# Attention output as probabilities times x1, with Wv multiplied behind, two batches side by side in TensorE's array

## The chip, the cores and the metric

The kernel runs on one core of one Trainium2 chip. The metric is the device time of one execution in microseconds (us), lower is better.

## The reference, cut to what matters

The input x is (32 batches, 256 frames, 64 channels), float32. A tokenizer (max over neighbours, blur of three taps, max over pairs) leaves h of (32, 128, 64). Then comes causal attention with one head, and a feed-forward part of eight experts of which each token uses two:

```python
h = tok(x)                                     # (32, 128, 64)
xn = layernorm(h)
Q, K, V = xn @ Wq + bq, xn @ Wk + bk, xn @ Wv + bv
h = h + softmax(causal(Q @ K.T / 8)) @ V       # the attention part
h = h + moe(layernorm(h))                      # router, top 2 of 8, gelu experts 64 -> 128 -> 64
```

The rows of the softmax sum to one, so P @ (x1 Wv + bv) is the same as (P @ x1) Wv + bv, where x1 is the normalised h.

## The kernel before, in words

The tokens of one batch (128) lie on the 128 partitions. A tile is four batches (J = 4, index j; j = 2 s + i), and there are eight tiles. All matrices of the layer are float32; a matrix product of float32 stands in the trace as two passes of TensorE, so `x8` on a row of the trace means four products. The experts' first product (`up`) is written as two products of a split weight, each one pass.

A tile goes through these stages. GpSimd and VectorE compute the moments, and GpSimd (`scale_1`) writes the normalised x1 to `xh1`, laid out as (tokens, i, s, channel). TensorE transposes it (`turn_x1`, L936), two batches at a time: the channels of batch s = 0 lie on partitions 0 to 63, those of s = 1 on 64 to 127. ScalarE copies the result to `x1t` (L453), with a one added. `project` multiplies it by the block matrix of Wq Wk (u, L943) and by the block matrix of Wv (v, L945). ScalarE copies u (`take_u`), VectorE mostly copies v (`take_v`, L608) to `v_sb`, which has a 65th column of ones for the row sums. `score` (L955) makes the scores, `smallest` (VectorE, L618) masks them and finds the row minimum, `exps` (ScalarE, L441) makes the probabilities, `turn_probs` (L963) transposes them, `take_probs` (ScalarE, L459) copies them. `attend` (L975) multiplies the probabilities of each batch by v with the 65th column, into the PSUM bank `mixed`. `residual` (VectorE) takes the reciprocal of the sums (L625) and adds the attention output to h (L628). `moments_2`, `turn_spread_2` (GpSimd, L357) and `scale_2` normalise again, `turn_x2` transposes, `logits` (L987), `rank`, `choose` and `weigh` are the router, `turn_w` (L999) transposes the weights of the experts, and a DMA by way of DRAM spreads them. `up(r, e)` (L902, L903) and the GELU (ScalarE, L481) make the hidden layer of expert e in two PSUM banks; `down(d, q)` (L916) multiplies a pair of experts, one in each half of the array's columns (128 rows, 64 columns), into `expert[q % 2]`; `combine(d, q)` (VectorE, L704) weighs the result and empties that bank, so `down(d, 3)` waits for `combine(d, 1)`. GpSimd adds the pairs up, `close` (L1010) transposes the sum, `finish` (VectorE) adds it to h.

The order of every engine is written out by hand. The loop `step(k)` runs for k = 3 to 7, with five tiles in flight: p = k is projected and scored, t = k - 1 is attended, r = k - 2 is in `up`, d = k - 3 in `down`, o = k - 4 is closed. TensorE's order in a step is: down(d,0), down(d,1), logits(r), up(r,0), turn_x1(p), up(r,1), turn_probs(t), project(p), close(o), attend(t), down(d,2), up(r,2), up(r,3), score(p), turn_w(r), up(r,4), up(r,5), down(d,3), up(r,6), up(r,7), turn_x2(t). For k = 3, down(d,0) and down(d,1) stand behind the attention. ScalarE's order is: take_x2(r), exps(t), take_x1(p), take_probs(t), GELUs 0 and 1, tanh for the router, take_u(p), GELUs 2 to 7, with a table load ahead of the Exps and one ahead of the first GELU. VectorE's order is: moments_1(p+1), rank(r), variance_1, choose(r), combine(d,0), take_v(p), finish(o), residual(t), weigh(r), moments_2(t), combine(d,1), take_w(r), scale_2(t), combine(d,2), combine(d,3), smallest(p). GpSimd's is: add_last(o), scale_1(p+1), turn_spread_2(t), add_first(d), add_third(d). In front of the loop and behind it the same functions are called in orders of their own, mixed in front with the blur products (`blur_even`, `blur_odd_first`, `blur_odd_rest`) of the tokenizer. Every wait is a semaphore with a constant count.

## Time and profile before

| | us |
|---|---|
| median of 3 runs (139.06 to 139.4) | 139.11 |
| the profiled execution, as a whole | 139.29 |
| its span, first to last instruction | 137.5 |
| TensorE busy (PE) | 127.6 (93%) |
| VectorE busy (DVE) | 106.4 (77%) |
| ScalarE busy (ACT) | 86.4 (63%) |
| GpSimd busy (POOL) | 56.6 (41%) |
| TensorE's granted clock, mean, as a share of 2.4 GHz | 0.996 |

PE stands for TensorE's products and PEld for its weight loads, which overlap them. A row of the timeline gives the start and the length in us, the engine, the line of the kernel, what is written and read, the shapes, and how many operations are merged (x4); in brackets is the idle time ahead of it and what ended that. The end of a product is modelled: it holds the time until the last result is there, so the distance from one start to the next, not the length, is what a product costs TensorE.

### The profile page before, as it was taken

What the parts mean: (1) busy time and instruction counts of PE and PEld (TensorE: products, weight loads), DVE (VectorE), ACT (ScalarE), POOL (GpSimd) and SP (SyncE); (2) the same over time, 40 slices, a digit from 0 to 9 for tenths busy, and PEclk for the clock granted to TensorE, in tenths of its full rate; (3) what the DMA queues carried; (4) which work ended last, traced back from release to release, by engine and by line L of the source; (5) the groups of instructions that cost most, each with busy time, mean ns of one, the idle gap of its engine ahead of it and who ended that gap; (6) DMA issues with size and microseconds to landing.
All of it is one profiled execution on the core that took longest, in us unless ns stands there. A gap on an engine that the chain in (4) does not pass through costs nothing.

```text
span 137.5 us, 2550 instructions
## 1 busy us (share of the span) xinstructions
PE 127.6 (93%) x664; PEld 75.6 (55%) x664; DVE 106.4 (77%) x534; ACT 86.4 (63%) x157; POOL 56.6 (41%) x64
## 2 busy tenths in 40 slices
PE   6997999668799999999999999999999899979992
PEld 2474555246467554774486559545754555433462
DVE  3279888999968789598889979994987678674581
ACT  4012462539569775987898599779977895816300
POOL 3002632050263339522980595256027305443770
PEclk9999999999999999999999999999999999999998
DMA  3999600000038003810571094118204900865702
GB/s 72 331 207 396 247 5 0 0 5 0 0 114 198 2 10 114 191 38 5 156 159 38 5 217 88 41 35 232 48 1 118 226 6 12 200 148 161 182 5 76
DMA packets 9166, 14.05 MB, mean 102 GB/s; under 512 B 960, under 2 KB 3520, under 8 KB 9152
## 3 DMA queue, kind: packets, MB, share of 16 engines
q1 hardware_dynamic: 8432, 13.12, 35.5%
q10 hardware_dynamic: 720, 0.77, 2.3%
q8 instruction: 6, 0.10, 0.3%
q14 instruction: 8, 0.07, 0.2%
HBM read 12.70 MB, written 1.18 MB: 101 GB/s over the span
## 4 chain that ended last, share of the span: by engine, by line
PE 68%; issue 3%; DVE 3%; POOL 1%; ACT 1%; DVEq 0%; POOLq 0%
PE expert L916 20%; PE hidden L902 12%; PE hidden L903 9%; PE mixed L975 4%; PE scores L955 3%; PE mixed L987 3%; PE turned L928 2%; PE turned L963 2%; PE scores L943 2%; PE scores L945 2%; PE turned L1010 1%; PE scores L916 1%; PE mixed L1010 1%; PE turned L999 1%; PE scores L936 1%
## 5 line engine op out<-in xcount | busy, mean ns | idle before, releaser
L481 ACT ACTIVATE g_sb<-hidden,b_f 128x512 f32<-128x512 f32 x64 | 40.6, 685 | 19.1 <-PE hidden L903 19.0
L916 PE MATMUL expert<-g_sb,w_b 128*64 128x512 f32 x120 | 30.4, 610 | 0.5 <-DVE yw L704 0.5
L902 PE MATMUL hidden<-x2t,w_hi 128*128 128x512 f32 x64 | 29.0, 454 | 0.6 <-ACT g_sb L481 0.4
L903 PE MATMUL hidden<-x2t,w_lo 128*128 128x512 f32 x64 | 25.2, 394 | 0.0
L704 DVE SCALAR_TENSOR_TENSOR yw<-expert,w_b,w_bc 128x512 f32<-128x512 f32 x30 | 22.0, 747 | 3.8 <-PE expert L916 3.5
L357 POOL TENSOR_TENSOR rstd<-ve,minus_half 128x4 f32<-128x4 f32 x8 | 8.1, 1010 | 33.4 <-DVE ve L643 33.4
L902 PEld LDWEIGHTS hidden<-x2t,w_hi 128*128 128x128 f32 x64 | 12.1, 189 | 14.9 <-issue 13.7
L375 POOL TENSOR_TENSOR y<-yw 128x512 f32<-128x512 f32 x8 | 10.3, 1287 | 10.2 <-DVE split L654 8.3
L337 POOL TENSOR_TENSOR rstd<-ve,minus_half 128x4 f32<-128x4 f32 x8 | 8.1, 1014 | 11.2 <-DVE ve L602 11.2
L903 PEld LDWEIGHTS hidden<-x2t,w_lo 128*128 128x128 f32 x64 | 12.1, 190 | 0.8
L916 PEld LDWEIGHTS expert<-g_sb,w_b 128*64 128x64 f32 x120 | 6.8, 135 | 10.3 <-issue 7.1
L441 ACT ACTIVATE probs<-masked,least 128x128 f32<-128x128 f32 x32 | 10.2, 390 | 2.5 <-DVE least L618 2.4
L380 POOL TENSOR_TENSOR y<-y,yw 128x512 f32<-128x512 f32 x8 | 10.2, 1279 | 3.6 <-DVE yw L704 2.7
L387 POOL TENSOR_TENSOR y_sum<-y,yw 128x512 f32<-128x512 f32 x7 | 8.9, 1270 | 3.7 <-DVE yw L704 2.9
L975 PE MATMUL mixed<-v_sb,probs_t 128*128 128x65 f32 x64 | 8.3, 273 | 2.0 <-DVE lg L661 1.3
L343 POOL TENSOR_TENSOR centred<-h_all,mom 128x256 f32<-128x256 f32 x7 | 4.3, 617 | 13.0 <-DVE mom L595 13.0
L975 PEld LDWEIGHTS mixed<-v_sb,probs_t 128*128 128x128 f32 x64 | 7.8, 191 | 3.1 <-ACT probs_t L459 3.1
L481 ACT ACT_TABLE_LOAD x7 | 9.0, 1283 | 0.4 <-DVE b_f L810 0.3
L569 DVE TENSOR_TENSOR y_all<-x_sb 128x1024 f32<-128x1024 f32 (+1 forms) x5 | 5.4, 1073 | 4.0 <-DMA x_sb<-in_x 4.0
L441 ACT ACT_TABLE_LOAD x6 | 7.7, 1283 | 0.1
L618 DVE CUSTOM_DVE_ANT_0 masked<-scores,mask 128x128 f32<-128x128 f32 x32 | 7.3, 285 | 0.4 <-PE scores L955 0.4
L987 PEld LDWEIGHTS mixed<-wr_hl,x2t 128*128 128x128 f32 x32 | 4.3, 190 | 5.8 <-issue 4.3
(143 smaller groups left out, 222.3 us busy)
## 6 DMA issues: line engine op xcount, KB each, us to landing
w_bc<-w_dram SPq DMA_DIRECT2D x30, 256.0 KB, 4.7
x_sb<-in_x SPq DMA_DIRECT2D x3, 768.0 KB, 7.7
out<-h_all SPq DMA_DIRECT2D x7, 128.0 KB, 1.9
x_sb<-in_x SPq DMA_DIRECT2D x2, 384.0 KB, 5.0
w_bc<-w_dram ACTq DMA_DIRECT2D x2, 256.0 KB, 5.1
w_cols_sb<-in_w_cols SPq DMA_DIRECT2D x1, 260.0 KB, 9.8
w_b<-in_w SPq DMA_DIRECT2D x1, 258.0 KB, 9.5
w_sb<-in_w SPq DMA_DIRECT2D x1, 256.0 KB, 6.2
```

The source lines that it names most:

```text
L337: nc.gpsimd.tensor_tensor(rstd1[n % 2][:], ve1[:], minus_half[:], ALU.pow).then_inc(rstd1_ready, 1)
L375: nc.gpsimd.tensor_tensor(y01[:], yw[0][:], yw[1][:], ALU.add).then_inc(sum_step, 1)
L380: nc.gpsimd.tensor_tensor(y012[:], y01[:], yw[2][:], ALU.add).then_inc(sum_step, 1)
L387: nc.gpsimd.tensor_tensor(y_sum[:], y012[:], yw[3][:], ALU.add).then_inc(sum_step, 1)
L441: nc.scalar.activation(probs[:, j], masked[:, j], ACT.Exp, bias=least[t % 2][:, j:j + 1], scale=-1.0).then_inc(probs_ready, 1)
L481: nc.scalar.activation(g_sb[r % 2][e][:], hidden[e % 2][:], ACT.Gelu, bias=b1_f[:, e:e + 1]).then_inc(g_ready, 1)
L704: V.scalar_tensor_tensor(out=yw[q][:], in0=pair_bank(d, q), scalar=b2_sb[:, q:q + 1], in1=w_bc[d % 2][:, q], op0=ALU.add, op1=ALU.mult).th ...
L902: MM(hidden[e % 2][:], w1_hi[:, e], x2t[r % 2][:], start=True, stop=False)
L903: MM(hidden[e % 2][:], w1_lo[:, e], x2t[r % 2][:], start=False, stop=True).then_inc(hidden_done, 1)
L916: last = MM(pair_bank(d, q)[half * C:(half + 1) * C], w2_sb[:, 2 * q + half], g_sb[d % 2][2 * q + half][:], start=True, stop=True)
L975: last = MM(mixed[:, j * T:j * T + C + 1], probs_t[:, j], v_sb[t % 2][:, j], start=True, stop=True)
L987: last = MM(mixed[:, j * T:j * T + 2 * E], x2t[r % 2][:, j * T:(j + 1) * T], wr_hl[:].rearrange("p s e -> p (s e)"), start=True, stop=True)
```

## The change

The product for v leaves `project`, and with it `take_v`, `v_sb` and their semaphores. In place of `attend` stand two steps. `gather(t)` multiplies, for each batch, x1 (the 64 columns of `xh1`, as stationary operand) by the transposed probabilities (128 columns, moving); the batches s = 0 and s = 1 of a pair i write to partitions 0 to 63 and 64 to 127 of the same columns of `mixed`, each with its half of the array's columns. `take_att(t)` copies the 128x256 result to `att_sb` (VectorE; for tile 0 ScalarE), and `attend(t)` multiplies it by the block matrix of Wv, with the shape that the product for v had. The row sums no longer come from a 65th column but from the Exps' `accum_out`, and their reciprocal is taken ahead of the wait for `attend`. bv no longer goes into Wv; GpSimd adds it to h in place (`add_bias`), behind each `scale_1`. `xh1` has three buffers, since `gather` reads it later.

In the loop, `gather` takes the place of `attend`, and `attend` stands behind `down(d, 2)` (for k = 3 behind `down(d, 0)` and `down(d, 1)`). On VectorE `take_v(p)` ahead of `finish(o)` is gone and `take_att(t)` stands behind it. In front of the loop `attend(0)` stands behind `blur_odd_rest(2)` and `attend(1)` behind `up(0, 2)`; behind the loop `attend(LAST)` stands behind `down(LAST - 2, 2)`.

```diff
 centred1 = sb("centred1", [P, J, C])
-xh1 = [sb(f"xh1_{i}", [P, 2, 2, C]) for i in range(2)]
+xh1 = [sb(f"xh1_{i}", [P, 2, 2, C]) for i in range(3)]
 x1t = sb("x1t", [P, 2 * T])
 ut = sb("ut", [P, 2 * T])
-v_sb = [sb(f"v_sb{i}", [P, J, C + 1]) for i in range(2)]
+
+att_sb = sb("att_sb", [P, 2 * T])
 least = [sb(f"least{i}", [P, J]) for i in range(2)]
...
 probs_t = sb("probs_t", [P, J, T])
+sums = [sb(f"sums{i}", [P, J]) for i in range(2)]
 rsum = sb("rsum", [P, J])
...
         pool.wait_ge(rstd1_ready, n + 1)
-        if n >= 2:
-            pool.wait_ge(x1_turned, n - 1)
-        nc.gpsimd.tensor_tensor(xh1[n % 2][:].rearrange("p i s c -> p s i c"),
+        if n >= 3:
+            pool.wait_ge(x1_turned, n - 2)
+            pool.wait_ge(gathered, n - 2)
+        nc.gpsimd.tensor_tensor(xh1[n % 3][:].rearrange("p i s c -> p s i c"),
                                 centred1[:].rearrange("p (s i) c -> p s i c", s=2),
...
+
+    def add_bias(n):
+        pool.wait_ge(rows_in, 16)
+        pool.wait_ge(xh1_ready, n + 1)
+        nc.gpsimd.tensor_tensor(batches(h_all, n), batches(h_all, n), bv_sb.unsqueeze(1).to_broadcast([P, J, C]),
+                                ALU.add).then_inc(biased, 1)
...
     scale_1(1)
+    add_bias(0)
+    add_bias(1)
...
             scale_1(p + 1)
+            add_bias(p + 1)
         turn_spread_2(t)
...
             nc.scalar.activation(probs[:, j], masked[:, j], ACT.Exp, bias=least[t % 2][:, j:j + 1],
-                                 scale=-1.0).then_inc(probs_ready, 1)
+                                 scale=-1.0, accum_out=sums[t % 2][:, j:j + 1]).then_inc(probs_ready, 1)
...
         if t >= 1:
-            act.wait_ge(attn_done, t)
+            act.wait_ge(gathered, t)
         nc.scalar.activation(probs_t[:].rearrange("p j t -> p (j t)"), turned[:], ACT.Copy).then_inc(probs_t_ready, 1)
-    def take_v(p):
-        act.wait_ge(v_done, p + 1)
-        if p >= 2:
-            act.wait_ge(attn_done, p - 1)
-        nc.scalar.activation(v_sb[p % 2][:, :, 0:C].rearrange("p (s i) c -> p i s c", s=2),
-                             scores[:, 1, 2 * T:4 * T].rearrange("p (i s c) -> p i s c", i=2, s=2),
-                             ACT.Copy).then_inc(v_ready, 1)
+    def take_att(t):
+        act.wait_ge(gathered, t + 1)
+        nc.scalar.activation(att_sb[:], mixed[:, 2 * T:4 * T], ACT.Copy).then_inc(att_ready, 1)
...
-    def take_v(p):
-        dve.wait_ge(v_done, p + 1)
-        if p >= 2:
-            dve.wait_ge(attn_done, p - 1)
-        V.tensor_copy(v_sb[p % 2][:, :, 0:C].rearrange("p (s i) c -> p i s c", s=2),
-                      scores[:, 1, 2 * T:4 * T].rearrange("p (i s c) -> p i s c", i=2, s=2)).then_inc(v_ready, 1)
+    def take_att(t):
+        dve.wait_ge(gathered, t + 1)
+        if t >= 1:
+            dve.wait_ge(attn_done, t)
+        V.tensor_copy(att_sb[:], mixed[:, 2 * T:4 * T]).then_inc(att_ready, 1)
...
     def residual(t):
+        dve.wait_ge(probs_ready, J * (t + 1))
+        V.reciprocal(rsum[:], sums[t % 2][:]).then_inc(rsum_ready, 1)
+        dve.wait_ge(rsum_ready, t + 1)
+        dve.wait_ge(biased, t + 1)
         dve.wait_ge(attn_done, t + 1)
-        V.reciprocal(rsum[:], mixed[:].rearrange("p (j c) -> p j c", j=J)[:, :, C]).then_inc(rsum_ready, 1)
-        dve.wait_ge(rsum_ready, t + 1)
         for j in range(J):
-            last = V.scalar_tensor_tensor(out=h2_all[:, J * t + j], in0=mixed[:, j * T:j * T + C],
+            last = V.scalar_tensor_tensor(out=h2_all[:, J * t + j], in0=mixed[:, j % 2 * T + j // 2 * C:j % 2 * T + (j // 2 + 1) * C],
                                           scalar=rsum[:, j:j + 1], in1=h_all[:, J * t + j],
...
             combine(d, 0)
-        take_v(p)
         if live(o):
             finish(o)
+        take_att(t)
         residual(t)
...
     V.tensor_scalar(wqk_t[:, 2], mixed[0:C, 2 * C:3 * C], bqk_c[:, 1:2], None, ALU.add).then_inc(wqk_t_ready, 1)
-    dve.wait_ge(rows_in, 16)
     for half in (slice(0, C), slice(C, P)):
-        last = V.scalar_tensor_tensor(out=wuv[half, 1, half], in0=bv_sb[half], scalar=1.0 / C,
-                                      in1=mixed[half, 3 * C:4 * C], op0=ALU.mult, op1=ALU.add)
+        last = V.tensor_copy(wuv[half, 1, half], mixed[half, 3 * C:4 * C])
     last.then_inc(attn_w_ready, 1)
...
     choose(0)
+    take_att(1)
     residual(1)
...
     take_w(0)
-    take_v(2)
     moments_1(3)
...
             pe.wait_ge(least_ready, TILES)
-            pe.wait_ge(v_ready, TILES)
         elif PAIRS * d + q >= 2:
...
         MM(scores[:, 0, 0:2 * T], wuv[:, 0], x1t[:], start=True, stop=True).then_inc(u_done, 1)
-        for i in range(2):
-            last = MM(scores[:, 1, (2 + i) * T:(3 + i) * T], x1t[:, i * T:(i + 1) * T], wuv[:, 1], start=True, stop=True)
-        last.then_inc(v_done, 1)
...
         pe.wait_ge(u_ready, p + 1)
-        pe.wait_ge(v_ready, p + 1)
         for i in range(2):
...
-    def attend(t):
+
+    def gather(t):
         pe.wait_ge(probs_t_ready, t + 1)
-        pe.wait_ge(v_ready, t + 1)
         if t == 0:
...
             pe.wait_ge(lg_ready, t)
-        for j in range(J):
-            last = MM(mixed[:, j * T:j * T + C + 1], probs_t[:, j], v_sb[t % 2][:, j], start=True, stop=True)
+        for i in range(2):
+            for s in range(2):
+                last = MM(mixed[s * C:(s + 1) * C, (2 + i) * T:(3 + i) * T], xh1[t % 3][:, i, s], probs_t[:, 2 * s + i],
+                          start=True, stop=True)
+        last.then_inc(gathered, 1)
+
+    def attend(t):
+        pe.wait_ge(att_ready, t + 1)
+        for i in range(2):
+            last = MM(mixed[:, i * T:(i + 1) * T], att_sb[:, i * T:(i + 1) * T], wuv[:, 1], start=True, stop=True)
         last.then_inc(attn_done, 1)
...
             close(o)
-        attend(t)
+        gather(t)
         if d == 0:
...
             down(d, 2)
+        attend(t)
         up(r, 2)
...
     blur_odd_first(2)
+    gather(0)
+    blur_odd_rest(2)
     attend(0)
-    blur_odd_rest(2)
     project(1)
...
     turn_probs(1)
-    attend(1)
+    gather(1)
     turn_x1(2)
     up(0, 2)
+    attend(1)
     up(0, 3)
...
     turn_probs(LAST)
+    gather(LAST)
+    down(LAST - 2, 2)
     attend(LAST)
-    down(LAST - 2, 2)
     up(LAST - 1, 2)
```

## Rows read from the trace of the kernel before

**Rows 1.** Page of the profile: the chain that ended last, shares of the span by engine.
```profile
PE 68%; issue 3%; DVE 3%; POOL 1%; ACT 1%; DVEq 0%; POOLq 0%
```

**Rows 2.** One step by stretch: length, busy PE, PEld, DVE, ACT, POOL; clock, DMA.
```profile
65.07:70.63 5.56, 5.56 (x32) 3.48 (x31) 4.58 (x34) 4.68 (x9) 4.64 (x5) 1.00 0.72 175
70.63:77.91 7.28, 7.28 (x46) 4.50 (x44) 6.71 (x29) 6.05 (x10) 2.41 (x3) 1.00 0.13 35
```

**Rows 3.** Timeline (start us, us, engine, line), TensorE from the projection to the next `up`.
```profile
70.63 0.66 PE L943 MATMUL scores<-x1t,wuv 128*128 128x256 f32 x2
...
71.12 0.61 PE L945 MATMUL scores<-wuv,x1t 128*128 128x128 f32 x4
...
71.57 0.63 PE L1010 MATMUL turned<-ident,y_sum 128*128 128x128 f32 x4
...
72.04 1.00 PE L975 MATMUL mixed<-v_sb,probs_t 128*128 128x65 f32 x8
...
72.97 1.08 PE L916 MATMUL expert<-g_sb,w_b 128*64 128x512 f32 x4
...
73.98 0.50 PE L902 MATMUL hidden<-x2t,w_hi 128*128 128x512 f32 x1
```

**Rows 4.** Timeline, ScalarE from the last GELUs to the copy of x1.
```profile
65.83 1.27 ACT L481 ACTIVATE g_sb<-hidden,b_f 128x512 f32<-128x512 f32 x2 [0.86 <-PE hidden L903]
...
67.60 1.28 ACT L441 ACT_TABLE_LOAD   x1
...
68.89 1.28 ACT L441 ACTIVATE probs<-masked,least 128x128 f32<-128x128 f32 x4
...
70.08 0.45 ACT L453 ACTIVATE x1t<-scores,one 128x256 f32<-128x256 f32 x1
```

**Rows 5.** Timeline, VectorE around the residual, and `down(d, 3)` on TensorE.
```profile
71.77 0.42 DVE L608 COPY v_sb<-scores 128x256 f32<-128x256 f32 x1
...
73.30 0.86 DVE L628 SCALAR_TENSOR_TENSOR h_all<-mixed,rsum,h_all 128x64 f32<-128x64 f32 x4
...
75.66 0.75 DVE L704 SCALAR_TENSOR_TENSOR yw<-expert,w_b,w_bc 128x512 f32<-128x512 f32 x1
...
76.90 1.08 PE L916 MATMUL expert<-g_sb,w_b 128*64 128x512 f32 x4
```

**Rows 6.** Timeline, accumulator reads on VectorE, and a short ACTIVATE with its follower.
```profile
66.65 0.08 DVE L618 DVE_READ_ACCUMULATOR2_ANT least<- 128x1 f32 x1
66.65 0.29 DVE L618 CUSTOM_DVE_ANT_0 masked<-scores,mask 128x128 f32<-128x128 f32 x1
...
73.90 0.21 ACT L485 ACTIVATE tanh_gap<-gap 128x8 f32<-128x8 f32 x1
...
74.00 0.38 ACT L473 ACTIVATE ut<-scores 128x256 f32<-128x256 f32 x1
```

**Rows 7.** Page, costliest groups: two GpSimd operations.
```profile
L357 POOL TENSOR_TENSOR rstd<-ve,minus_half 128x4 f32<-128x4 f32 x8 | 8.1, 1010 | 33.4 <-DVE ve L643 33.4
...
L343 POOL TENSOR_TENSOR centred<-h_all,mom 128x256 f32<-128x256 f32 x7 | 4.3, 617 | 13.0 <-DVE mom L595 13.0
```

**Rows 8.** Timeline, tile 1 ahead of the loop.
```profile
32.36 0.86 DVE L628 SCALAR_TENSOR_TENSOR h_all<-mixed,rsum,h_all 128x64 f32<-128x64 f32 x4
...
32.61 0.47 PE L902 MATMUL hidden<-x2t,w_hi 128*128 128x512 f32 x1 [0.43 <-ACT g_sb L481]
...
35.51 0.28 PE L999 MATMUL turned<-ident,w_sb 128*32 128x128 f32 x1
...
37.47 0.38 PE L955 MATMUL scores<-x1t,ut 64*128 64x128 f32 x2 [0.69 <-DVE v_sb L608]
```

**Rows 9.** Timeline, the last tile, behind the loop.
```profile
109.78 1.11 PE L975 MATMUL mixed<-v_sb,probs_t 128*128 128x65 f32 x8 [0.69 <-ACT probs_t L459]
...
113.44 0.75 DVE L704 SCALAR_TENSOR_TENSOR yw<-expert,w_b,w_bc 128x512 f32<-128x512 f32 x1
...
117.63 0.61 PE L987 MATMUL mixed<-wr_hl,x2t 128*128 128x16 f32 x4 [0.22 <-ACT x2t L446]
```

More of the change, by code:

```diff
@@ L402, in _ @@
             turn_spread_2(1)
+            add_bias(2)
             scale_1(3)
+            add_bias(3)
             for k in range(3, TILES):
@@ L512, in _ @@
             take_x1(1)
+            take_att(0)
             take_u(1)
-            take_v(1)
             exps(1)
@@ L562, in _ @@
                 V.memset(iota[:, e:e + 1], float(e))
-            for i in range(2):
-                V.memset(v_sb[i][:, :, C:C + 1], 1.0)
             def pool_pairs(g):
@@ L789, in take_w1_rest @@
                                 ALU.subtract).then_inc(ffn_w_ready, 1)
-            take_v(0)
             pool_pairs(2)
@@ L829, in _ @@
             combine(LAST - 2, 0)
+            take_att(LAST)
             residual(LAST)
@@ L935, in turn_x1 @@
                 for i in range(2):
-                    last = nc.tensor.transpose(scores[:, 1, i * T:(i + 1) * T], xh1[p % 2][:, i].rearrange("p s c -> p (s c)"), ident[:])
+                    last = nc.tensor.transpose(scores[:, 1, i * T:(i + 1) * T], xh1[p % 3][:, i].rearrange("p s c -> p (s c)"), ident[:])
                 last.then_inc(x1_turned, 1)
```

7 lines of the change are left out of this document (4 added, 3 removed).

## The prediction

> **What bounds the kernel now.** I read the chain of the page first: TensorE carries 68% of the span on the path to the end, every other engine 3% or less [rows 1]. The view by stretches then shows what this means inside the loop (`step(k)`, five times, k = 3 to 7). One step takes 5.56 + 7.28 = 12.84 us and TensorE is busy through all of it, at full clock [rows 2]. The reader should see two halves: from the last pair of `up` (its sixth expert) to the projection of x1 (`project`, L943), and from there to the next such `up`. Attention stands in the second half: projections at 70.63 and 71.12, closing transposes at 71.57, the attention product at 72.04, `down` at 72.97, `up` at 73.98 [rows 3].
>
> Then I asked how much slack the other engines have in that step, because a saving on TensorE counts only as far as they can follow.
> ScalarE has none in the first half: GELUs 6 and 7 start as their product ends (65.83), then come the copy of x2, a table load at 67.60, four Exps at 68.89 and the copy of x1 at 70.08, which ends at 70.53, 0.10 before `project` starts [rows 3, 4]. TensorE's own work reaches `project` at the same moment, so the two chains tie; I take 0.05 us of slack, as the weights of `project` are loaded ahead of it.
> VectorE has some in the second half: attention is done at 73.04, the residual's four operations start at 73.30 (a reciprocal lies between), and `combine(d, 1)` behind them and `moments_2` ends at 75.66 + 0.75 = 76.41, while `down(d, 3)`, which overwrites the bank that it empties, starts at 76.90 [rows 3, 5]. That is 0.49 of slack.
>
> **TensorE, per tile.** Removed: the product for v, 71.57 - 71.12 = 0.45, and the old attention product, 72.97 - 72.04 = 0.93. The latter has 65 columns but eight weight loads of 128, 0.116 each, no faster than the 0.11 that a pass of 128 columns takes on L945: it is bound by loading [rows 3]. Added: `attend`, of the shape of the v product, 0.45; and `gather`, eight passes of 128 columns with 64-column weights, in two halves of the array. `down` shows what halves do: its four passes stand in 1.01 for start to start, although each is 512 columns long (four times the 0.11 of 128 columns, so 1.76 in a row) [rows 3]. So two passes run at a time and `gather` costs between 4 x 0.11 = 0.44 and 8 x 0.11 = 0.88; I take 0.50, near the lower end, as `down` has this form. Net: 0.45 + 0.93 - 0.45 - 0.50 = 0.43 less in a tile; counting the wait for `take_att` below, 0.40.
>
> `take_att` (VectorE) replaces `take_v`: the same 128x256 copy, 0.42 [rows 5]. It is queued behind `finish`, so it ends about 0.95 after `gather`, under the 1.01 of `down(d, 2)`, which stands between `gather` and `attend` [rows 3]. If that cover were gone, it would cost 0.6. I count 0.03.
>
> **The residual comes later.** Count from `project` (p0 = 70.63). Before, attention is done at p0 + 2.41. After: 0.49 (u) + 0.47 (close) + 0.50 (`gather`) + 1.01 (`down`) + 0.03 + 0.60 (`attend` to its last result, by L945) = p0 + 3.10 [rows 3]. The reciprocal has left the path: the residual starts at p0 + 3.15 instead of 73.30 - 70.63 = 2.67. From there to the end of `combine(d, 1)` VectorE needs 76.41 - 73.30 = 3.11, unchanged [rows 5]: p0 + 6.26. TensorE, 0.40 ahead, wants `down(d, 3)` at 76.90 - 70.63 - 0.40 = p0 + 5.87, and gets it at p0 + 6.32 with the signal: it waits 0.45. The saving of 0.40 is thus given back 3 us later, and the second half ends 0.05 later than before. `weigh` and its transpose, and `scale_2` with the transpose of x2, stand behind the same residual; both keep a few tenths of slack.
>
> **Row sums on ScalarE.** `accum_out` needs a read of the accumulator behind each Exp, which no row of this kernel shows on ScalarE. On VectorE it is an instruction of its own, 0.08 long, and the next operation starts with it (both at 66.65): hidden [rows 6]. On ScalarE the shortest ACTIVATE lasts 0.21, and its follower starts 0.10 later [rows 6]. So a read takes between 0 (as on VectorE) and 0.21 (nothing overlaps it). I take 0.10, the step between two short ones: 0.40 for four. The four Exps end 0.40 later, the copy of x1 too, and behind it `project`; with 0.05 of slack, 0.35 per step. The first half has no other work to give: what TensorE gained was in the other half. So the step becomes 12.84 + 0.05 + 0.35 = 13.24.
> The Trainium skill's page "VectorE: DVE Perf Modes", section "Two Vector instructions with no wait between them", says that an operation that also writes its accumulator out is two instructions; rows 6 agree for VectorE, and no row here shows ScalarE.
>
> **Costs taken as nothing.** `add_bias` on GpSimd (one 128x256 operation, 0.62) goes ahead of `turn_spread_2`, where GpSimd waits 33.4 us over eight tiles, 4.2 each [rows 7]; without that wait it would cost its 0.62 on the way to x2. The third `xh1`, the memsets, the copy that takes the place of the bias product on Wv, and the wait on `rows_in` (moved behind) are off the path.
>
> **Ahead of the loop.** Tile 0: the v product is gone ahead of `score(0)` and `take_v(0)` from VectorE's queue, 0.45 earlier; `attend(0)` stands behind a blur product, which gives about that back to the residual. Zero, plus 0.40 for Exps each of which is awaited. Tile 1: `attend(1)` now stands behind `up(0, 2)`, which waits for the first GELU until 32.61. It ends near 33.76, the residual starts at 33.80 instead of 32.36: 1.44 late. The transpose of the weights waits for VectorE at 35.51 already, so TensorE is 1.44 late there; it wins back the wait for v_sb (0.69) that `score(2)` had at 37.47 [rows 8]. Its Exps have room. Some 0.1 of products is saved besides: 0.60. Together 1.0.
>
> **Behind the loop (tile 7).** TensorE idles 0.69 for the probabilities [rows 9], so Exps add 0.40 and the shorter products save nothing. Attention is done 0.50 + 1.01 + 0.60 - 1.11 = 1.0 later, the residual 0.8; `combine` at 113.44 and x2 follow it, and about half is slack: 0.40 on `logits(LAST)` at 117.63, from which router, spread and the rest follow [rows 9]. Between 0 and 0.8. Together 0.80.
>
> **Sum.** 1.0 + 5 x 0.40 + 0.80 = 3.8 us. The profiled execution took 139.29 (span 137.5, 1.8 around it); the median of the three runs is 139.11. So 142.9.
>
> **A rule against the change.** Rows first: `up` behind `down` starts 0.15 later than four passes of two abreast would allow (1.01 against 0.86) [rows 3]. The Trainium skill's page "TensorEngine Tiling (Array Packing)", section "Key Properties", says that a change of tiling mode drains the engine; that is in accord. In a step `gather` stands right beside `down(d, 2)`, so the number of changes is the same; tiles 0 and 1 get one more pair each. By the rule the sum would be 0.2 to 0.4 more.
>
> **Rivals.**
> (1) TensorE stays the bound, faster than before: the two waits that I add in a step (0.45 ahead of `down(d, 3)`, 0.35 ahead of `project`) are mostly not there, because the reads are hidden as on VectorE and `combine(d, 1)` comes in time. Then five steps save 0.40 each: -2.0, with 0.6 and 0.3 outside the loop -1.1: 138.0. It decides from the point where both waits together take under 0.40 a step. For it speaks a TensorE without gaps; against it, slack of only 0.49 and 0.05.
> (2) Reads hidden, `combine` late: 0.60 + 5 x 0.05 + 0.40 = 1.2: 140.3.
> (3) Each read drains ScalarE, 0.21: 1.2 + 7 x 0.84 = 7.1, less the slack, 146.0.
> (4) The halves don't overlap in `gather`, that is, the change doesn't do what it says: 0.4 more in seven tiles on top of the forecast, 145.7. `down` speaks against it.
>
> **How the numbers follow.** Forecast 0.45, rival 1 0.16, rival 2 0.17, rival 3 0.12, rival 4 0.10. A measurement here tells 0.3% (0.4 us) from no change. Faster 0.15 and same 0.05 (rival 1 and its neighbourhood), slower 0.80. The range leaves out half of rival 1 and the upper half of rivals 3 and 4: 138.6 to 146.0.
>
> **What would show it.** In the trace of the changed kernel: a new kind of row on ScalarE behind each Exp, its share of the distance between Exps against 0.10; `project` directly behind the end of the copy of x1; `down(d, 3)` waiting for `combine(d, 1)` by some 0.4; `gather` to `down` 0.5; a residual 3.15 after `project`; steps of 13.2 us. If the steps are 12.4, rival 1 is right; if ScalarE's first half is unchanged, my price of the reads is wrong.

## The result, and the profile after

| | before | after |
|---|---|---|
| median of the runs (us) | 139.25 (139.06 to 139.8, 4 runs) | 146.47 (146.12 to 147.15, 4 runs) |
| profiled execution / its span (us) | 139.29 / 137.5 | 146.19 / 144.3 |
| TensorE busy (us, share) | 127.6, 93% | 129.2, 90% |
| ratio, 95% | | 1.052 (1.048 to 1.057) |

The kernel became slower by 7.2 us. The forecast had been 142.9 in a range of 138.6 to 146.0: the sign was right, the rise was nearly twice the 3.8 us of the sum, and the time lies 0.5 us above the range.

The page of the changed kernel, the chain that ended last (shares of the span by engine), answers to [rows 1].
```profile
PE 58%; DVE 25%; ACT 9%; issue 6%; DVEq 0%; ACTq 0%
```
TensorE fell from 68% of the path to 58%, VectorE rose from 3% to 25%, and ScalarE from 1% to 9%. The bound has gone from one engine to chains that pass through three.

Step 5 of the loop in the view by stretches (length, busy PE, PEld, DVE, ACT, POOL; clock, DMA), cut at the same two places as [rows 2]: the last pair of `up`, the projection, the next such `up`.
```profile
68.36:74.25 5.89, 5.86 (x32) 3.48 (x30) 5.22 (x37) 5.05 (x13) 4.78 (x5) 1.00 0.71 171
74.25:82.05 7.80, 7.15 (x43) 3.91 (x43) 6.06 (x26) 6.04 (x10) 3.02 (x4) 1.00 0.10 28
```
The first half is 0.33 longer (5.56 before), the second 0.52 (7.28 before), and there TensorE now has 0.65 us without a row.

Timeline of TensorE in that second half (start us, us, engine, line, tile; in brackets the idle time before and what ended it), which answers to [rows 3] and to the last row of [rows 5]. L952 is `project`, L1023 `close`, L981 `gather`, L988 `attend`, L925 `down`, L912 `up`.
```profile
74.25 0.70 PE L952 MATMUL scores<-x1t,wuv 128*128 128x256 f32 x2
75.00 0.63 PE L1023 MATMUL turned<-ident,y_sum 128*128 128x128 f32 x4
75.56 0.66 PE L981 MATMUL mixed<-probs_t,xh 128*64 128x128 f32 x8
76.05 1.03 PE L925 MATMUL expert<-g_sb,w_b 128*64 128x512 f32 x4
77.01 0.71 PE L988 MATMUL mixed<-wuv,att_sb 128*128 128x128 f32 x4
77.47 0.48 PE L912 MATMUL hidden<-x2t,w_hi 128*128 128x512 f32 x1
...
81.04 1.08 PE L925 MATMUL expert<-g_sb,w_b 128*64 128x512 f32 x4 [0.60 <-DVE yw L715]
```
The weight loads of the same passes (PEld), where a stop shows that a matmul's row covers:
```profile
74.25 0.30 PEld L952 LDWEIGHTS scores<-x1t,wuv 128*128 128x128 f32 x2 [0.22 <-ACT x1t L469]
74.97 0.42 PEld L1023 LDWEIGHTS turned<-ident,y_sum 128*128 128x128 f32 x4 [0.42 <-issue]
75.56 0.42 PEld L981 LDWEIGHTS mixed<-probs_t,xh 128*64 128x64 f32 x8 [0.17 <-issue]
...
77.00 0.52 PEld L988 LDWEIGHTS mixed<-wuv,att_sb 128*128 128x128 f32 x4 [0.81 <-DVE att_sb L618]
```
The reader should see the starts: `close` 0.75 behind `project`, though the one product left between them (u) needs 0.49 [rows 3]; `gather` costs 0.49 (75.56 to 76.05); `down(d, 3)` at 81.04 waits 0.60 for VectorE's `combine(d, 1)`.

Timeline of ScalarE, which answers to [rows 4]:
```profile
70.90 1.28 ACT L457 ACT_TABLE_LOAD   x1
72.19 0.40 ACT L457 ACTIVATE probs<-masked,least 128x128 f32<-128x128 f32 x1
72.50 0.19 ACT L457 ACTIVATION_READ_ACCUMULATOR probs<-masked,least 128x1 f32 x1
72.59 0.39 ACT L457 ACTIVATE probs<-masked,least 128x128 f32<-128x128 f32 x1
...
73.65 0.19 ACT L457 ACTIVATION_READ_ACCUMULATOR probs<-masked,least 128x1 f32 x1
73.75 0.45 ACT L469 ACTIVATE x1t<-scores,one 128x256 f32<-128x256 f32 x1
74.26 0.60 ACT L475 ACTIVATE probs_t<-turned 128x512 f32<-128x512 f32 x1
```
There is a read of the accumulator, 0.19 long, behind each Exp (two of the four pairs are left out here). From the first Exp to the copy of x1 it is 73.75 - 72.19 = 1.56 instead of 70.08 - 68.89 = 1.19 [rows 4]: 0.37 for four, 0.09 each. The copy of the probabilities, which `close` waits for, ends at 74.86.

Timeline of VectorE, which answers to [rows 5]:
```profile
76.47 0.42 DVE L618 COPY att_sb<-mixed 128x256 f32<-128x256 f32 x1
...
77.86 0.86 DVE L639 SCALAR_TENSOR_TENSOR h_all<-mixed,rsum,h_all 128x64 f32<-128x64 f32 x4 [0.89 <-PE mixed L988]
...
80.15 0.75 DVE L715 SCALAR_TENSOR_TENSOR yw<-expert,w_b,w_bc 128x512 f32<-128x512 f32 x1
```
The residual starts 77.86 - 74.25 = 3.61 behind `project`; it was 2.67, and 3.15 was forecast.

**Where the 6.8 us of span lie.** I set the starts of the router's product `logits` against each other (40.90 and 42.70 for tile 1, 68.49 and 71.79 for tile 3, and so on to 117.63 and 124.39 for the last): the changed kernel is 0.33 late at tile 0, 1.80 at tile 1, 2.45 at tile 2, then 0.85 later with each step (3.30, 4.15, 5.01, 5.87), 6.76 at the last. So 1.8 ahead of the loop, 4.1 in its five periods (0.65 in the first, 0.85 in each of the others) and 0.9 behind it, where the sum had 1.0, 2.0 and 0.8.

### The profile page after: what moved, and what is told of

It is laid out like the page before. It is cut to its first block, busy times and chain, and to the rows that moved or that the text cites. A ratio compares the mean times of both kernels' runs of the same rounds, so it can differ in the third digit from the quotient of the medians.

```text
span 144.3 us, 2601 instructions
## 1 busy us (share of the span) xinstructions
PE 129.2 (90%) x664; PEld 72.1 (50%) x664; DVE 106.1 (74%) x532; ACT 89.6 (62%) x189; POOL 64.1 (44%) x72
## 3 DMA queue, kind: packets, MB, share of 16 engines
q1 hardware_dynamic: 8432, 13.12, 34.0%
## 4 chain that ended last, share of the span: by engine, by line
PE 58%; DVE 25%; ACT 9%; issue 6%; DVEq 0%; ACTq 0%
PE expert L925 18%; PE hidden L912 7%; PE hidden L913 5%; DVE h_all L639 4%; DVE yw L715 4%; PE mixed L988 4%; PE turned L870 4%; ACT probs L457 3%; DVE stats L647 3%; PE mixed L981 3%; PE scores L952 2%; PE turned L968 2%; DVE mom L651 2%; DVE y_all L579 2%; PE mixed L1000 2%
## 5 line engine op out<-in xcount | busy, mean ns | idle before, releaser
L925 PE MATMUL expert<-g_sb,w_b 128*64 128x512 f32 x120 | 30.1, 603 | 3.6 <-DVE yw L715 3.6
L912 PE MATMUL hidden<-x2t,w_hi 128*128 128x512 f32 x64 | 29.4, 459 | 0.8 <-ACT g_sb L493 0.7
L913 PE MATMUL hidden<-x2t,w_lo 128*128 128x512 f32 x64 | 25.7, 402 | 0.0
L368 POOL TENSOR_TENSOR rstd<-ve,minus_half 128x4 f32<-128x4 f32 x8 | 8.1, 1016 | 37.2 <-DVE ve L654 37.2
L912 PEld LDWEIGHTS hidden<-x2t,w_hi 128*128 128x128 f32 x64 | 12.3, 192 | 10.1 <-issue 8.8
L457 ACT ACTIVATE probs<-masked,least 128x128 f32<-128x128 f32 x32 | 12.5, 390 | 3.4 <-DVE least L627 3.3
L639 DVE SCALAR_TENSOR_TENSOR h_all<-mixed,rsum,h_all 128x64 f32<-128x64 f32 x32 | 6.9, 277 | 10.3 <-PE mixed L988 10.3
L925 PEld LDWEIGHTS expert<-g_sb,w_b 128*64 128x64 f32 x120 | 7.3, 136 | 13.3 <-ACT g_sb L493 8.0
L340 POOL TENSOR_TENSOR rstd<-ve,minus_half 128x4 f32<-128x4 f32 x8 | 9.1, 1138 | 9.6 <-DVE ve L612 9.6
L988 PEld LDWEIGHTS mixed<-wuv,att_sb 128*128 128x128 f32 x32 | 4.8, 207 | 5.5 <-DVE att_sb L618 4.1
```

The lines of the kernel that those rows point to most:

```text
L340: nc.gpsimd.tensor_tensor(rstd1[n % 2][:], ve1[:], minus_half[:], ALU.pow).then_inc(rstd1_ready, 1)
L457: nc.scalar.activation(probs[:, j], masked[:, j], ACT.Exp, bias=least[t % 2][:, j:j + 1], scale=-1.0, accum_out=sums[t % 2][:, j:j + 1]).t ...
L639: last = V.scalar_tensor_tensor(out=h2_all[:, J * t + j], in0=mixed[:, j % 2 * T + j // 2 * C:j % 2 * T + (j // 2 + 1) * C], scalar=rsum[: ...
L912: MM(hidden[e % 2][:], w1_hi[:, e], x2t[r % 2][:], start=True, stop=False)
L913: MM(hidden[e % 2][:], w1_lo[:, e], x2t[r % 2][:], start=False, stop=True).then_inc(hidden_done, 1)
L925: last = MM(pair_bank(d, q)[half * C:(half + 1) * C], w2_sb[:, 2 * q + half], g_sb[d % 2][2 * q + half][:], start=True, stop=True)
```

## The experiments

My theory after the traces: (A) the loop is bound by chains through ScalarE and VectorE, and four waits of known size make the loss: the reads (0.33 in a step), the wait ahead of `close` (0.26), the rest of the later residual, and TensorE's clock in tile 1 (0.7 once). The rival (B): the reads cost nearly all of it. Of each step I give two lengths, from the transposes of x2 (L937 in the changed kernel) to the projection two tiles on, the half that ScalarE ends, and from there to the next transposes of x2, the half that attention and VectorE end.

| kernel | x2 to project | project to x2 | step | median (us) | ratio to before, 95% |
|---|---|---|---|---|---|
| before | 4.53 | 8.30 | 12.83 | 139.25 | |
| after | 4.86 | 8.84 | 13.70 | 146.47 | 1.048 to 1.057 |
| reads_alone | 4.86 | 8.31 | 13.17 | 142.13 | 1.012 to 1.024 |
| no_reads | 4.53 | 9.03 | 13.56 | 145.04 | 1.036 to 1.047 |
| close_free | 4.86 | 8.59 | 13.45 | 145.22 | 1.036 to 1.049 |
| v_again | 4.86 | 9.03 | 13.89 | 148.11 | 1.053 to 1.067 |
| combine_first | 4.75 | 8.55 | 13.30 | 143.78 | 1.025 to 1.036 |
| three | 4.75 | 8.37 | 13.12 | 142.10 | 1.015 to 1.021 |
| four | 4.76 | 8.42 | 13.18 | 142.91 | 1.021 to 1.030 |
| four_no_reads | 4.75 | 8.41 | 13.16 | 141.66 | 1.014 to 1.023 |
| four_sums_pool | 4.75 | 8.73 | 13.48 | 144.37 | 1.032 to 1.040 |
| five | 4.67 | 8.52 | 13.19 | 142.88 | 1.022 to 1.029 |
| five_no_reads | 4.60 | 8.41 | 13.01 | 141.58 | 1.013 to 1.020 |
| five_no_spread | 4.52 | 8.28 | 12.80 | 140.21 | 1.004 to 1.008 |

**The reads taken out of the changed kernel, and put alone into the one before.**
```diff
-                                         scale=-1.0, accum_out=sums[t % 2][:, j:j + 1]).then_inc(probs_ready, 1)
+                                         scale=-1.0).then_inc(probs_ready, 1)
...
+            for i in range(2):
+                V.memset(sums[i][:], 16.0)
```


> The changed kernel without accum_out on the Exps; the row sums are a constant set once, so they are left out. The first half of a step (up(r, 6) to project) took 5.89 us in the changed kernel and 5.56 before. Theory A (the four reads cost 0.09 each on ScalarE's path to project, and the removed product for v had covered the wait of the closing transposes for probs_t): the first half falls back to 5.56, but probs_t then ends later against project, as before (0.80 behind its start instead of 0.61), so the closing transposes wait longer and a step falls by only about 0.15, from 13.69 to 13.5; with 0.35 each for tiles 0 and 7: 145.0 us. Theory B (the reads are the whole loss, TensorE is the bound otherwise): steps of 12.9, 141.5 us.

For the kernel before, the reverse, into a buffer that nothing uses:
```diff
+        sums = [sb(f"sums{i}", [P, J]) for i in range(2)]
...
-                                         scale=-1.0).then_inc(probs_ready, 1)
+                                         scale=-1.0, accum_out=sums[t % 2][:, j:j + 1]).then_inc(probs_ready, 1)
```


> The kernel before with accum_out on the four Exps into a scratch tile that nobody reads, all else as before. Theory A: 0.09 per read on the path to project, less 0.05 of slack, 0.33 a step; five steps and 0.37 for each of tiles 0 and 7: 139.2 + 2.4 = 141.6. Rival: each read takes its row's whole 0.19: 0.7 a step, 144.3. Rival: hidden behind TensorE, 139.2.

Measured: 145.04 and 142.13. B falls, and both times are within 0.6 us of A's (145.0 and 141.6). Alone the reads cost the kernel before 0.33 in a step and 142.13 - 139.49 = 2.6 us in all; taken out of the changed kernel they give back only 1.4. The table says why: the first half of no_reads is back at 4.53, but the second has grown from 8.84 to 9.03. Timeline of TensorE in no_reads:
```profile
85.98 0.67 PE L954 MATMUL scores<-x1t,wuv 128*128 128x256 f32 x2
86.92 0.63 PE L1025 MATMUL turned<-ident,y_sum 128*128 128x128 f32 x4 [0.28 <-ACT probs_t L475]
```
`project` is earlier, but `close` (L1025 here) now stands 0.94 behind it and names its releaser: the copy of the probabilities.

**Close freed of the probabilities.** Its transposes go to the other bank of `scores`, and `score` waits for `finish` instead.
```diff
-            return turned if o <= LAST - 4 else mixed
+            return scores[:, 1] if o <= LAST - 4 else mixed[:]
...
+                if live(p - 4):
+                    pe.wait_ge(o_ready, p - 3)
...
-                if o <= LAST - 4:
-                    pe.wait_ge(probs_t_ready, o + 4)
-                elif o == LAST - 3:
+                if o == LAST - 3:
```


> The changed kernel, but the closing transposes of the loop write to the bank of scores that is idle between project and score, so they no longer wait for the copy of the probabilities out of the bank turned; score waits for finish instead. Theory A (the lost cover): the transposes start 0.50 behind project instead of 0.75, gather 1.05 instead of 1.31, and a step is 0.26 shorter, 13.43: 146.4 - 1.3 = 145.1. Rival: what the transposes wait for is something else (GpSimd's sum, a mode of the array): 146.4.

Measured: a step of 13.45, 145.22 us. Timeline of TensorE in close_free:
```profile
86.85 0.70 PE L952 MATMUL scores<-x1t,wuv 128*128 128x256 f32 x2
87.39 0.60 PE L1023 MATMUL scores<-ident,y_sum 128*128 128x128 f32 x4
87.92 0.66 PE L983 MATMUL mixed<-probs_t,xh 128*64 128x128 f32 x8
```
`gather` now stands 1.07 behind `project` instead of 1.31, and the second half is 0.25 shorter: the whole wait was on the path. It acts in four of the five steps, as nothing is closed for k = 3, so the trace gives it 1.0 us.

**The removed product put back beside it**, its result unused.
```diff
+                if p >= 3:
+                    for i in range(2):
+                        MM(scores[:, 1, (2 + i) * T:(3 + i) * T], x1t[:, i * T:(i + 1) * T], wuv[:, 1], start=True, stop=True)
```


> The changed kernel with the product for v computed again behind the projection in the loop (p >= 3); its result is used by nobody. Theory A (the removed product had covered the wait for probs_t): the transposes start 0.94 behind project instead of 0.75, so 0.45 us of added products cost 0.19 a step: 146.3 + 1.0 = 147.3. Rival (TensorE's own time is the bound of this half): 0.45 a step, 148.6.

Measured: 0.19 in a step, for work of 0.45 [rows 3]. The other 0.26 lay in the wait: the removed v product had been its cover. The median, 148.11, lies between two pairs of runs, 147.2 and 147.3 at a mean clock of 1.0 and 0.988, and 148.9 and 149.1 at 0.977; the profile is of the latter. There the clock is at 0.52 and 0.63 from 14 to 16 and 16 to 18, at 0.50 from 28 to 30 and 0.71 from 30 to 32, and `logits(0)` starts at 29.52 instead of 27.82. The added products first stand behind the projection at 47.63, so they can't have brought these falls: the clock differs between executions by itself.

**Attend in tile 1 ahead of the third `up`, and `combine(d, 1)` ahead of the residual.**
```diff
-            up(0, 2)
             attend(1)
+            up(0, 2)
```


> The changed kernel, attend(1) directly behind turn_x1(2), ahead of up(0, 2), which waits for the first GELU. Theory A: the residual of tile 1 starts at about 33.6 instead of 34.91 (32.36 before), the TensorE clock stays at full, logits(1) comes at about 41.4 instead of 42.70: 145.2. Rival (the fall of the clock near 33 us has another cause): the clock falls to half again between 33 and 37, and half of the gain is gone: 145.8.

```diff
-                residual(t)
-                weigh(r)
-                moments_2(t)
                 if d == 0:
                     combine(d, 0)
                 combine(d, 1)
+                residual(t)
+                weigh(r)
+                moments_2(t)
```


> The changed kernel with combine(d, 1) (for k = 3 combine(d, 0) too) ahead of residual(t) on VectorE, where VectorE waits 0.9 us for attend. Theory A (the late residual holds combine(d, 1) back, and with it down(d, 3)): the wait of 0.60 of down(d, 3) is gone, steps of 13.1 to 13.2 in place of 13.69: 146.3 - 2.8 = 143.5. Rival (down(d, 3) stands late for another reason, or weigh and scale_2 become the next to be late): steps of 13.5 or more, 145.5.

Measured for attend1_early: 145.73 us, the rival's 145.8 and not my 145.2, though the rival's fall of the clock is absent from its profile. The step stays 13.70. `logits(1)` stands 13.76 behind `logits(0)` instead of 14.88, but 0.69 of that is the clock: close_free, whose clock is 1.00 there too, has 14.19. The 0.43 that is left is lost again in step 4, where `logits(3)` comes 14.21 behind `logits(2)` instead of 13.69. Timeline of VectorE there:
```profile
60.90 0.75 DVE L715 SCALAR_TENSOR_TENSOR yw<-expert,w_b,w_bc 128x512 f32<-128x512 f32 x1 [1.17 <-DMA w_bc<-w_dram]
```
`combine(d, 0)` waits there for the spread weights, so the reordering alone gains nothing.

Measured for combine_first: a step of 13.30 and 143.78 us, 2.7 less. Timeline of VectorE, then of TensorE, in combine_first:
```profile
75.98 0.74 DVE L715 SCALAR_TENSOR_TENSOR yw<-expert,w_b,w_bc 128x512 f32<-128x512 f32 x1
...
77.03 0.86 DVE L639 SCALAR_TENSOR_TENSOR h_all<-mixed,rsum,h_all 128x64 f32<-128x64 f32 x4 [0.23 <-PE mixed L988]
...
79.56 1.08 PE L925 MATMUL expert<-g_sb,w_b 128*64 128x512 f32 x4
```
`combine(d, 1)` fits into the time in which VectorE waited for attention, and `down(d, 3)` no longer waits.

**Three of these together** (close_free, attend1_early and combine_first).

> close_free, attend1_early and combine_first together: the changed kernel without its three late steps, the reads of the Exps kept. Theory A: the second half of a step then takes 6.9 us (7.28 before, 7.80 changed), the first 5.89 (5.56 before), so steps of 12.8, as long as before; outside the loop it is 1.5 longer than before: 140.8. Rival (the three are not independent, another wait comes up): steps of 13.2, 142.8.

Measured: a step of 13.12, 142.10 us: near the rival's numbers, not mine. The gains of the three don't add up as A had them. Timeline of VectorE and TensorE in three:
```profile
84.57 0.60 DVE L678 TENSOR_TENSOR gap<-best 128x4 f32<-128x4 f32 x1
...
86.05 0.74 DVE L715 SCALAR_TENSOR_TENSOR yw<-expert,w_b,w_bc 128x512 f32<-128x512 f32 x1
...
86.18 0.66 PE L983 MATMUL mixed<-probs_t,xh 128*64 128x128 f32 x8
86.94 1.08 PE L925 MATMUL expert<-g_sb,w_b 128*64 128x512 f32 x4
```
`down(d, 2)` stands 0.76 behind `gather` where 0.49 is its own time: it waits for `combine(d, 0)`, which ends at 86.79. That is the next wait in the row. The copy of `gather`'s result moved ahead of `finish` as well (four), and the same without the reads:
```diff
+                take_att(t)
                 if live(o):
                     finish(o)
-                take_att(t)
```


> The kernel of the run three, and take_att(t) ahead of finish(o) on VectorE. There attend started 2.78 us behind project, held by take_att, which stood behind combine(d, 0) and finish. Theory A (VectorE's queue is the next to be late): attend starts 2.55 behind project, steps of 12.85 in place of 13.12: 141.0. Rival (finish is then late in its turn, and score behind it): steps of 13.1, 142.1.

> The kernel of the run four without accum_out, the row sums left out (a constant instead). Theory A (with the cover and the order mended, only the reads still stand between TensorE's saving and the time): the first half of a step takes 5.56, a step 12.5: 138.6, under the kernel before. Rival (the second half has no more to give than 7.28): steps of 12.85, 139.9.

Measured: 142.91 and 141.66; both miss. The second half didn't shrink (8.42 and 8.41), since the step was not bound by that copy. So I also took the sums off ScalarE while keeping them: GpSimd halves the probabilities twice, VectorE adds the 32 columns left. An excerpt of the edit:
```diff
+            def add_up(t):
+                pool.wait_ge(probs_ready, J * (t + 1))
+                nc.gpsimd.tensor_tensor(half_sums[:], probs[:, :, 0:64], probs[:, :, 64:128], ALU.add).then_inc(summed, 1)
...
-                dve.wait_ge(probs_ready, J * (t + 1))
+                dve.wait_ge(summed, 2 * t + 2)
+                V.tensor_reduce(sums[t % 2][:], part_sums[:], AX.X, ALU.add).then_inc(sums_ready, 1)
```


> The kernel of the run four with the row sums made elsewhere: GpSimd adds halves of the probabilities twice (256 and 128 columns a tile, about 1.0 us where it waits for 3), VectorE reduces the last 32 columns where it waits for attend. Nothing is left out. Theory A: 0.1 a step more than four_no_reads, 139.0, equal to the kernel before or just under it. Rival (GpSimd's and VectorE's operations lengthen one another, and both are now dense): 140.5.

Measured: 144.37, worse than four and above both numbers. ScalarE's half stays 4.75, as in four_no_reads, since in both the copy of x1 waits 0.16 or 0.17 for a product of TensorE, and VectorE's grows by 0.31: the reduce, 0.27 at 75.68, stands with the reciprocal behind it right ahead of the residual.

**The last binder looked for.** In five, `combine(d, 2)` goes ahead of `scale_2`, which waits for GpSimd; then the reads are left out; then the factor of the second norm is a constant too.
```diff
-                scale_2(t)
                 combine(d, 2)
+                scale_2(t)
...
-                dve.wait_ge(rstd2_ready, t + 1)
-                V.tensor_tensor(xh2[:], batches(h2_all, t), rstd2[:].unsqueeze(2).to_broadcast([P, J, C]),
+                V.tensor_tensor(xh2[:], batches(h2_all, t), rstd_fixed[:].unsqueeze(2).to_broadcast([P, J, C]),
```


> The kernel of the run four with combine(d, 2) ahead of scale_2(t) on VectorE, where VectorE waits 0.94 us for GpSimd's power. In four, steps took 13.17 with the reads of the Exps and 13.16 without them. Theory C (with the reads, ScalarE's chain from the transpose of x2 over the table load, four Exps with reads and x1 to project takes 4.76 and binds; combine(d, 2) behind scale_2 binds only where the reads are gone): no change, 13.15, 142.7. Rival (combine(d, 2), late, holds the next down(d, 0) and with it the step): 12.95, 141.6.

> five without accum_out, the row sums left out. Theory C: from the transpose of x2 to project TensorE needs 4.53, as in the kernel before, instead of 4.75, so steps of 12.94 against 13.16 in four_no_reads: 141.66 - 1.1 = 140.5. Rival (the late residual keeps the step at 13.16 by way of x2): 141.5.

> five_no_reads, and the second normalisation's spread is a constant, so the chain from attention to x2 is some 1.1 us shorter; row sums and spread are left out. Theory C (that chain, longer by the extra stage of the change, is the last that holds TensorE): the transpose of x2 waits for nothing, steps of 12.7: 139.3. Rival (TensorE alone binds by then): 12.94, 140.5.

Measured: 142.88, 141.58 and 140.21. The first is as I had it; the second is the rival's number (141.5); the third lies between mine (139.3) and the rival's (140.5). Only with both the reads and the wait for GpSimd gone is the step (12.80) that of before (12.83), and even then the whole is 1.006 (1.004 to 1.008) times the time of before. The 0.43 that TensorE saves is still not there, only 0.03 of a step is: in five_no_spread `down(d, 2)` stands 0.71 behind `gather`, behind `combine(d, 0)` as in three, which takes 0.22 of it. The same profile has small losses for the rest: 0.06 from `close` to `gather` (0.53, where `close` to the old attention product was 0.47), 0.02 for `attend` itself (0.47 against 0.45), and 0.09 from `up(r, 2)` to `down(d, 3)` (3.01 against 2.92). No run separates these.

**The order of `gather`'s products**, batch inside half instead of half inside batch.
```diff
-                for i in range(2):
-                    for s in range(2):
+                for s in range(2):
+                    for i in range(2):
```


> The changed kernel, gather's four products in the order s = 0, 0, 1, 1 instead of 0, 1, 0, 1, so that neighbours use the same half of the array. Theory A (neighbours in different halves run side by side, and only they): gather takes 0.9 instead of 0.49 to the start of down, and with attend, residual and down(d, 3) behind it a step is 0.4 longer: 148.5. Rival (the order of four products makes no difference, as TensorE takes them from its queue): 146.3.

Measured: 146.59, a step of 13.70. My theory had the halves of the array run one after the other in this order; it falls. Timeline of TensorE in gather_rows:
```profile
75.33 0.66 PE L981 MATMUL mixed<-probs_t,xh 128*64 128x128 f32 x8
75.82 1.03 PE L925 MATMUL expert<-g_sb,w_b 128*64 128x512 f32 x4
```
Again 0.49: the order of the products makes no difference here.

**The bias left out, and TensorE kept busy in tile 1.** no_bias leaves out `bv`.
```diff
-                nc.gpsimd.tensor_tensor(batches(h_all, n), batches(h_all, n), bv_sb.unsqueeze(1).to_broadcast([P, J, C]),
-                                        ALU.add).then_inc(biased, 1)
+                pass
...
-                dve.wait_ge(biased, t + 1)
```


> The changed kernel without add_bias; bv is left out of the result. Theory A (GpSimd has room for it everywhere in the loop): steps of 13.7 as before; at most the 0.3 by which pool_pairs(3) was longer beside it in front of the loop: 146.1. Rival (it delays VectorE by sharing, or turn_spread_2): 0.3 a step less, 144.6.

warm1 only adds three products whose results nothing uses, in the gap ahead of `up(0, 2)`:
```diff
             turn_x1(2)
+            keep_warm(3)
             up(0, 2)
```


> The changed kernel with three bf16 products of 512 columns, used by nobody, behind turn_x1(2), where TensorE waits for the first GELU. In the profile of the changed kernel the granted clock was 0.50 from 34 to 36 us, and in close_free, the same up to there, 1.00, with logits(1) 0.69 earlier against logits(0). Theory (TensorE's idle time ahead of it brought the fall): the clock stays at 1.00 in every run, logits(1) 14.2 behind logits(0) instead of 14.9: 145.7. Rival (the fall is by chance, as it was absent in one of five executions): clocks as before, 146.4.

Measured: no_bias 145.16; warm1 145.61, with more work. The loop of no_bias is unchanged (13.67). The clock is 1.00 in tile 1 of its profile, and that is 0.7 of its 1.3 us; from `logits(0)` to the last `logits` no_bias takes 95.67 and warm1, at the same clock, 95.93. So `add_bias` costs 0.3 us there, where I had nothing: it is off the path inside a step, but not quite free. Tile 1 of the changed kernel first, the view by stretches (the last three columns are the granted clock, the DMA share and GB/s):
```profile
32.00:34.00 2.00, 1.30 (x6) 0.91 (x5) 0.95 (x8) 1.87 (x6) 0.00 (x0) 0.80 0.00 0
34.00:36.00 2.00, 2.00 (x8) 1.71 (x8) 1.06 (x6) 0.98 (x2) 0.00 (x0) 0.50 0.00 0
36.00:38.00 2.00, 1.46 (x4) 0.51 (x2) 1.90 (x12) 0.73 (x2) 0.90 (x1) 0.85 0.00 0
```
The timeline of the changed kernel there, which answers to [rows 8]:
```profile
32.94 0.55 PE L912 MATMUL hidden<-x2t,w_hi 128*128 128x512 f32 x1 [0.70 <-ACT g_sb L493]
...
33.72 1.05 PE L988 MATMUL mixed<-wuv,att_sb 128*128 128x128 f32 x4
...
38.06 0.28 PE L1012 MATMUL turned<-ident,w_sb 128*32 128x128 f32 x1 [0.60 <-DVE w_sb L699]
...
34.91 0.86 DVE L639 SCALAR_TENSOR_TENSOR h_all<-mixed,rsum,h_all 128x64 f32<-128x64 f32 x4 [1.93 <-PE mixed L988]
```
And `attend(1)` in warm1:
```profile
33.45 0.60 PE L988 MATMUL mixed<-wuv,att_sb 128*128 128x128 f32 x4
```
In the changed kernel TensorE stood idle for 1.31 ahead of `gather` at 31.21 and for 0.70 ahead of `up(0, 2)`, with 0.59 from `gather` to the next product between them (before: 1.30, 0.43 and 0.91), and then its granted clock is at half speed, 1.2 GHz, from 34 to 36: `attend(1)` has a row of 1.05, against 0.60 at the full 2.4 GHz in warm1. In warm1 the clock is 1.00 in all three stretches, and from `logits(0)` to `logits(1)` it is 14.19 instead of 14.88. So the fall costs 0.7 us; close_free has 14.19 as well, with no added work.

What brings the fall is not shown. Below are the stretches from 34 to 36 of close_free and of four, in this order:
```profile
34.00:36.00 2.00, 1.92 (x8) 0.95 (x6) 1.63 (x10) 1.46 (x3) 0.00 (x0) 1.00 0.00 0
34.00:36.00 2.00, 2.00 (x6) 1.52 (x6) 1.84 (x12) 1.02 (x2) 0.00 (x0) 0.50 0.00 0
```
close_free runs the same instructions as the changed kernel up to there, with the same 0.70 of idle time, and has no fall. four has `attend(1)` ahead of `up(0, 2)`, as attend1_early has, and falls where attend1_early does not. Over all executions the mean clock is 0.988 or less in three of the four of after, in two of four of close_free, in none of the four of warm1, and in 12 of the 34 executions of the kernel before that ran beside the experiments. Four executions of warm1 are too few to say that its three products keep the clock up. And the kernel before loses time with such falls too: those 12 executions have a median of 139.8 us, the other 22 one of 139.2.

## Why the prediction was right or wrong

**Right.** `gather` was put at 0.50 and took 0.49; `down` with its halves was the right pattern, and rival 4 falls. A read was put at 0.10 and took 0.09; rivals 1 and 2 (hidden) and 3 (0.21 each) fall. That the numbers of rivals 3 and 4, 146.0 and 145.7, lie nearest to the measured 146.47 is luck: neither mechanism is there. The first half of a step was to grow by 0.35 and grew by 0.33. That the saving on TensorE would be given back in a wait of `down(d, 3)` for `combine(d, 1)` is what the trace shows (0.60 against 0.45), and what combine_first confirms by taking it away.

**The step that failed** is "The residual comes later", with its result that the second half ends 0.05 later. It ended 0.52 later. Its terms, as starts of step 5:

| | forecast | measured |
|---|---|---|
| `project` to `close` | 0.49 | 0.75 |
| `close` to `gather` | 0.47 | 0.56 |
| `gather` to `down` | 0.50 | 0.49 |
| `down` to `attend` | 1.04 | 0.96 |
| `attend` to the residual | 0.65 | 0.85 |
| residual to end of `combine(d, 1)` | 3.11 | 3.04 |
| from there to `down(d, 3)` | 0.06 | 0.14 |
| together | 6.32 | 6.79 |

More than half of the 0.47 is one missing term: I removed the product for v and counted its 0.45 as saved, but it stood between `project` and a transpose that waits for ScalarE's copy of the probabilities. In the changed kernel that copy follows directly behind the copy of x1, which `project` itself waits for, and ends 0.61 behind the start of `project` (74.86 - 74.25), so 0.26 of the saving could not come. close_free and v_again show it from both sides. I took 0.60 for `attend` from the row of the v product on L945; its row here is 0.71 long, and the residual starts 0.85 behind `attend` instead of 0.65. Over five periods the excess is 2.07 us.

Of the step from `close` to `gather`, 0.09 is a stop that the sum lacked: the loads of `gather` start at 75.56 behind 0.17 of idle time that no releaser explains. The Trainium skill's page "TensorEngine Tiling (Array Packing)", section "Key Properties", says that a change of tiling mode drains the engine. The row is in accord with that; no run tests it alone. I had charged no such change in the loop, because `gather` stands beside `down`; the pair of changes indeed only moved, but the entry now lies on the path to the residual.

**Ahead of the loop** I had 1.0 and it is 1.8. Tile 0 came out near (0.33 against the 0.40 of the Exps), but in part by luck: in the profiled executions `project(0)` starts at 13.35 in the changed kernel and at 13.58 before, and counted from there `logits(0)` is 0.56 later (14.47 against 13.91). The reads are 0.34 of that (14.13 in no_reads); the other 0.22 I had not seen. Tile 1 would be near without the fall of the clock, 1.80 - 0.69 = 1.11 in all; I had looked at the clock in the loop only. `add_bias`, put at nothing, costs the 0.3 us above over the whole run. **Behind the loop** 0.8 became 0.9. Timeline of TensorE in the last tile, after, which answers to [rows 9]:
```profile
116.00 0.66 PE L981 MATMUL mixed<-probs_t,xh 128*64 128x128 f32 x8 [0.69 <-ACT probs_t L475]
...
121.48 1.08 PE L925 MATMUL expert<-g_sb,w_b 128*64 128x512 f32 x4 [0.23 <-DVE yw L715]
...
124.39 0.61 PE L1000 MATMUL mixed<-wr_hl,x2t 128*128 128x16 f32 x4 [0.22 <-ACT x2t L462]
```
Two of the waits are those of before; the 0.23 ahead of `down(d, 3)` at 121.48 is new. `gather` is 116.00 - 109.78 = 6.22 later than the old attention product, 0.35 more than `logits` a tile earlier (forecast 0.40 for the Exps), and from there to the last `logits` it takes 8.39 instead of 7.85, 0.54 where the "about half" of 0.8 stood.

**The sum again:** 1.80 + 4.07 + 0.93 = 6.8 us of span. The excess over 3.8 is 2.07 from the second half, 0.8 from tile 1, 0.13 from the end. **The range** took its upper end from rivals about single prices (the read, the halves). Neither was true, and it had nothing for covers lost inside the forecast's own chain or for the clock; each was small, and they added up.

**What is settled, what isn't.** The loss is in the reads, in the wait ahead of `close`, in `combine(d, 1)` behind the late residual, and in the clock of tile 1. By the medians, each in its own run against 146.47, they are 1.4, 1.3, 2.7 and 0.9, together 6.3 of 7.2. But the medians also hold how often the clock fell. The traces, from `logits(0)` to the last `logits`, are the better measure: with tile 1 at full clock the changed kernel takes 95.93 (warm1), no_reads 94.78 and close_free 94.92, that is 1.2 and 1.0 less (the reads cost 0.3 more in tile 0); combine_first, whose clock fell as in after, takes 94.38 against 96.57, 2.2 less. The kernel before takes 90.14. So the first three are shown, each by taking it away. The clock's 0.7 is measured, but that the change brings it is not shown. The parts overlap: close_free, attend1_early and combine_first together (three) leave 142.10. No version tried beats the kernel before. In five_no_spread 0.22 of the missing 0.4 of each step is the wait for `combine(d, 0)`; the rest is read from one trace and not tested.

## What to carry to other kernels

When a product is taken out, look at what the next instruction waits for: a wait that the product covered appears at once, and only the rest is saved. When TensorE has no gaps, VectorE's and ScalarE's chains may be as long as it; a saving on TensorE that lengthens one of them by two more stations (a copy and a second product) can be a loss, as here, and the order on VectorE's queue should be changed along with it, as `combine(d, 1)` ahead of the residual shows. Look at the granted clock in every stretch, not only in the loop, and in several executions, before a difference between two traces is put down to the change: here one fall of the clock is worth 0.7 us, and it comes and goes in kernels that are the same up to it.
